# Graph network kernel: the reverse scatter-adds hold one tile back and send it in front of the next group

**Profile.** The page is one execution under the profiler, slowest core; times in us unless marked ns, Lnnn a source line. Parts: engine busy times, 40 slices in busy tenths (PEclk is TensorE's granted clock), DMA queues, the critical chain, the costliest instruction groups (busy, mean ns, idle before and its releaser), DMA issues.

```text
span 6874.1 us, 120647 instructions
## 1 busy us (share of the span) xinstructions
PE 4502.4 (65%) x24175; PEld 3132.1 (46%) x24175; DVE 3865.4 (56%) x9150; ACT 2485.7 (36%) x5008; POOL 4676.9 (68%) x4342
## 2 busy tenths in 40 slices
PE   5651776776888666665777774556888887887000
PEld 4431666665555333333444443444554555665000
DVE  6662998887444544443444444997444445999000
ACT  6650554554444111111111112444555554555000
POOL 7771776776765566665666667776776776775777
PEclk9995887887999766667888885556999998888555
DMA  4449776776777444444665665997776776887111
GB/s 106 103 103 45 210 211 188 208 209 186 218 216 209 89 68 67 69 69 79 122 124 118 124 120 140 272 269 230 210 209 189 210 210 194 247 250 231 47 45 41
DMA packets 1434301, 1075.02 MB, mean 156 GB/s; under 512 B 906178, under 2 KB 1087746, under 8 KB 1434204
## 3 DMA queue, kind: packets, MB, share of 16 engines
q1 hardware_dynamic: 1107820, 931.20, 44.9%
q0 software_dynamic: 225920, 141.24, 15.2%
q10 hardware_dynamic: 100464, 1.61, 3.1%
HBM read 710.83 MB, written 391.04 MB: 160 GB/s over the span
## 4 chain that ended last, share of the span: by engine, by line
POOL 40%; issue 20%; DMA 13%; DVE 11%; PE 10%; ACT 2%; ACTq 1%; DVEq 1%; SPq 1%; POOLq 0%
POOL stack L683 16%; POOL V L675 7%; POOL T L675 7%; POOL got L683 6%; DMA T<-summed,idx_sum 5%; DMA V<-summed,idx_sum 5%; POOL out_rows L663 4%; PE bank L712 3%; DVE key L1479 2%; DVE nres L1416 2%; PE bank L875 2%; PE bank L809 1%; ACTq L975 1%; PE bank L864 1%; ACT summed L1054 1%
## 5 line engine op out<-in xcount | busy, mean ns | idle before, releaser
L786 PE MATMUL bank<-eye,stack 128*128 128x128 f32 x2744 | 518.1, 321 | 823.3 <-DVE stack L1294 234.8
L1479 DVE TENSOR_TENSOR_SCAN key<-side,key,bank 64x512 f32<-64x512 f32 x686 | 870.4, 1269 | 275.0 <-PE bank L884 253.3
L683 POOL DMA_INDIRECT stack<-G,idx_src_own x784 | 765.0, 976 | 317.9 <-issue 264.4
L683 POOL DMA_INDIRECT stack<-T,idx_src_own x784 | 748.9, 955 | 289.1 <-issue 289.1
L675 POOL DMA_INDIRECT V<-summed,idx_sum x392 | 623.9, 1592 | 380.6 <-ACT summed L1054 263.4
L675 POOL DMA_INDIRECT T<-summed,idx_sum x392 | 621.7, 1586 | 362.1 <-ACT summed L1054 239.4
L786 PEld LDWEIGHTS bank<-eye,stack 128*128 128x128 f32 x2744 | 357.1, 163 | 926.9 <-issue 926.2
L1335 DVE TENSOR_TENSOR_SCAN back<-side,back,bank 64x512 f32<-64x512 f32 x196 | 249.3, 1272 | 909.1 <-PE bank L772 896.4
L911 PE MATMUL bank<-wide,brows 128*68 128x512 f32 (+7 forms) x1568 | 730.8, 632 | 0.0
L1054 ACT COPY summed<-bank 128x272 f32<-128x272 f32 (+1 forms) x196 | 74.3, 379 | 1593.5 <-DMA V<-summed,idx_sum 824.0
L1003 ACT ACTIVATE wide_n<-bank 128x512 f32<-128x512 f32 x686 | 412.1, 601 | 486.0 <-PE bank L796 477.5
(11 more groups left out here) (251 smaller groups left out, 9895.6 us busy)
## 6 DMA issues: line engine op xcount, KB each, us to landing
side<-same_d SPq DMA_DIRECT2D x784, 128.0 KB
T<-nres SPq DMA_DIRECT2D x294, 256.0 KB
nrows<-T SPq DMA_DIRECT2D x294, 256.0 KB
src_rows<-src_d SPq DMA_DIRECT2D x196, 256.0 KB
shared<-T SPq DMA_DIRECT2D x196, 256.0 KB
G<-nres SPq DMA_DIRECT2D x196, 256.0 KB
nrows<-G SPq DMA_DIRECT2D x196, 256.0 KB
T<-res SPq DMA_DIRECT2D x294, 128.0 KB
```

The costliest lines, as they stand in the source:

```text
L683: pool.indirect_dma_start(into[q][:, j, 0:w], None, table[p.fwd], bass.IndirectOffsetOnAxis(idx_all[p.fwd_idx][:, cols[j]], 0)).then_inc(g ...
L786: last = T.transpose(tile_of(bank[b][0:width, :], j), stack[q][:, j, 0:width], eye[:, :])
L1479: V.tensor_tensor_scan(key[b][0:D, :], side[q][:, :], a, key[1 - b][0:D, EG - 1:EG], p.agg[0], p.agg[1]).then_inc(s["agg_ready"].sem, 1)
```

**Timings so far.**

- time, median of 3 runs: 6920.45 us (6918.22 to 6924.61)
- profiled execution: time, span: 6875.85 us, 6874.1 us
- busy: PE, DVE, ACT, POOL: 4502.4, 3865.4, 2485.7, 4676.9 us
- mean granted TensorE clock: 0.792
- scatters of r1 (V), 392: begin at 2259.0, the last at 3212.7 us
- scatters of r2 (T2), 392: begin at 3238.7, the last at 4196.5 us

**Task.**

```python
def _graphconv_left(x, s, d, n):
    deg = jnp.maximum(segment_sum(ones_like(s), s, num_segments=n), 1.0)
    msg = (x / deg[:, None])[s]
    return segment_sum(msg, d, num_segments=n)

def _sage_layer(x, s, d, n, W, b, use_activation):
    h = concatenate([x, _graphconv_left(x, s, d, n)], axis=1) @ W + b
    return relu(h) if use_activation else h

x = _sage_layer(x, src, dst, n, W1, b1, True)
x = _sage_layer(x, dst, src, n, W2, b2, True)     # adds rows by src: stage r1
x = _sage_layer(x, usrc, udst, n, W3, b3, False)  # both ways: stages r2 and l2c
```

**Modification.** The first tile of each group isn't scattered with its group. Its sources' rows in the next group are added to it, if it holds the row that is scattered for its source, and it is scattered in front of the next group's three other tiles, under a semaphore of its own (`added_first`). `match` compares each tile with the later tiles of its group and with the first tile of the group before; for that, DVE marks the rows of a first tile that keep their source (`rep_col`, `rep_eye`), and a product with ones on PE spreads the marks over all partitions (`turn_reps`). The kept row of a source is now the last one instead of the first. Each stage ends with a tail that scatters the last held tile. The two PSUM banks of the node product in r2 become one.

```diff
...
-            return dict(load_rows=6, load_side=6, load_nodes=6, load_resid=3, receive=4, turn=4, scan=3, match=2,
+            return dict(load_rows=6, load_side=5, load_nodes=6, load_resid=3, receive=4, turn=4, scan=3, match=2,
...
+        starts = [max(k, 1) * P for k in range(ET)]
+        lengths = [EG + P - a for a in starts]
+        equal = [[wide[:, b * sum(lengths) + sum(lengths[:k]):][:, 0:lengths[k]] for k in range(ET)] for b in two]
+        first_equal = [wide[:, 2 * sum(lengths) + q * P:][:, 0:P] for q in ring]
...
-            return bank[7 if p.hidden else 6 + b]
+            return bank[7 if p.hidden else 6 if p.rev else 6 + b]
...
-                        paced(sp, sp_pace, s["equal_ready"].after(ph, g - RING))
+                        paced(sp, sp_pace, s["equal_ready"].after(ph, g - RING + 1))
...
-                        pool.wait_ge(added, 16 * (COLS * rev_ph.index(ph) + ET * (g + 1)))
-                        for j in range(ET):
+                        r = rev_ph.index(ph)
+                        pool.wait_ge(added_first, 16 * (GROUPS * r + g + 1))
+                        if g:
+                            pool.indirect_dma_start(
+                                table[p.rev_sum], bass.IndirectOffsetOnAxis(idx_all["sum"][:, at + ET:at + ET + 1], 0),
+                                summed[b][:, 3 * w:4 * w], None, compute_op=ALU.add).then_inc(added_first, 16)
+                        pool.wait_ge(added, 16 * 3 * (GROUPS * r + g + 1))
+                        for j in range(1, ET):
                             pool.indirect_dma_start(
                                 table[p.rev_sum], bass.IndirectOffsetOnAxis(idx_all["sum"][:, at + j:at + j + 1], 0),
-                                summed[b][:, j * w:(j + 1) * w], None, compute_op=ALU.add).then_inc(added, 16)
+                                summed[b][:, (j - 1) * w:j * w], None, compute_op=ALU.add).then_inc(added, 16)
+                        if g == GROUPS - 1:
+                            pool.wait_ge(tail_summed, r + 1)
+                            pool.wait_ge(added_first, 16 * (GROUPS * r + g + 2))
+                            pool.indirect_dma_start(
+                                table[p.rev_sum], bass.IndirectOffsetOnAxis(idx_all["sum"][:, 0:1], 0),
+                                summed[1 - b][:, 3 * w:4 * w], None, compute_op=ALU.add).then_inc(added_first, 16)
...
-                        pe.wait_ge(*s["nbiased" if p.node_bias else "nres_ready"].after(ph, g - 2))
+                        pe.wait_ge(*s["nbiased" if p.node_bias else "nres_ready"].after(ph, g - (1 if p.rev else 2)))
...
-                    for k in reversed(range(ET)):
-                        cols = slice(0, (k + 1) * P)
-                        last = T.matmul(bank[3][0:w, cols], brows[b][:, k, 0:w], equal[b][:, k, cols], start=k == ET - 1,
-                                        stop=k == 0, skip_group_check=True)
+                    begins = isinstance(g, int) and g == 0
+                    for k in range(ET):
+                        last = T.matmul(bank[3][0:w, starts[k] - P:EG], brows[b][:, k, 0:w], equal[b][k], start=k == 0,
+                                        stop=begins and k == ET - 1, skip_group_check=True)
+                    if not begins:
+                        last = T.matmul(bank[3][0:w, 3 * P:EG], brows[1 - b][:, 0, 0:w], first_equal[(q - 1) % RING],
+                                        start=False, stop=True, skip_group_check=True)
                     last.then_inc(s["deduped"].sem, 1)
+                def turn_reps(gr, p=p, ph=ph):
+                    b = gr.q % 2
+                    pe.wait_ge(*s["rep_ready"].after(ph, gr.n))
+                    settle(pe, pe_pace)
+                    T.matmul(bank[7][:, 0:P], ones[:, :], rep_eye[b][:, :], start=True,
+                             stop=True).then_inc(s["rep_turned"].sem, 1)
...
-                        run_skewed(pe, ((a["last"], turn_last), (a["dedupe"], dedupe), (a["back"], turn_back),
-                                        (a["turn"], turn), (a["combine_nodes"], combine_nodes),
+                        run_skewed(pe, ((a["last"], turn_last), (a["match"], turn_reps), (a["dedupe"], dedupe),
+                                        (a["back"], turn_back), (a["turn"], turn), (a["combine_nodes"], combine_nodes),
                                         (a["turn_nodes"], turn_nodes)))
+                        r, w = rev_ph.index(ph), width[p.rev_sum]
+                        pe.wait_ge(*s["dedup_ready"].after(ph, GROUPS - 1))
+                        T.matmul(bank[3][0:w, 3 * P:EG], brows[1][:, 0, 0:w], first_equal[(GROUPS - 1) % RING], start=True,
+                                 stop=True).then_inc(tail_deduped, 1)
+                        pe.wait_ge(tail_ready, r + 1)
+                        pe.wait_ge(*s["summed_ready"].after(ph, GROUPS - 1))
+                        T.transpose(bank[4][:, 3 * w:4 * w], dedup_t[0][0:w, 3 * P:EG],
+                                    eye[0:w, 0:w]).then_inc(tail_turned, 1)
...
-                    act.wait_ge(*s["deduped"].after(ph, g - 2))
+                    act.wait_ge(*s["deduped"].after(ph, g - 1))
...
-                    act.wait_ge(added, 16 * (COLS * rev_ph.index(ph) + ET * g))
+                    r = rev_ph.index(ph)
+                    act.wait_ge(added, 16 * 3 * (GROUPS * r + g))
+                    act.wait_ge(added_first, 16 * (GROUPS * r + g))
...
-                        last = V.tensor_scalar(equal[b][:, k, 0:(k + 1) * P], src_row[q][:, 0:(k + 1) * P],
-                                               src_f[:, span(at * ET + k, 1)], None, ALU.is_equal)
+                        V.tensor_scalar(equal[b][k][:, 0:EG - starts[k]], src_row[q][:, starts[k]:EG],
+                                        src_f[:, span(at * ET + k, 1)], None, ALU.is_equal)
+                    V.tensor_scalar(first_equal[q], src_row[q][:, 0:P], src_f[:, span(at * ET, 1)], None,
+                                    ALU.is_equal).then_inc(s["equal_main"].sem, 1)
+                    if ph == "r1":
+                        V.tensor_tensor(dup[:, 3, :], spare[:, :], idx_all["src_own"][:, cols],
+                                        ALU.subtract).then_inc(s["spare_off"].sem, 1)
+                        dve.wait_ge(*s["equal_main"].after(ph, g))
+                        masked = [a[:, :, :].rearrange("p j d -> p (j d)") for a in nrows]
+                        V.scalar_tensor_tensor(out=masked[0][:, 0:P], in0=first_equal[q], scalar=1.0, in1=later[:, 0:P],
+                                               op0=ALU.mult, op1=ALU.mult, accum_out=dup[:, 1, 0:1])
+                        V.scalar_tensor_tensor(out=masked[0][:, P:EG], in0=equal[b][0][:, 0:EG - P], scalar=1.0,
+                                               in1=later[:, P:EG], op0=ALU.mult, op1=ALU.mult, accum_out=dup[:, 0, 0:1])
+                        for k in range(1, ET):
+                            last = V.scalar_tensor_tensor(
+                                out=masked[k][:, 0:EG - starts[k]], in0=equal[b][k][:, 0:EG - starts[k]], scalar=1.0,
+                                in1=later[:, 0:EG - starts[k]], op0=ALU.mult, op1=ALU.mult, accum_out=dup[:, 0, k:k + 1])
+                        last.then_inc(s["dup_main"].sem, 1)
+                    dve.wait_ge(*s["rep_turned"].after(ph, g))
+                    settle(dve, dve_pace)
+                    for k in range(ET):
+                        last = V.scalar_tensor_tensor(
+                            out=equal[b][k][:, EG - starts[k]:], in0=src_row[(q - 1) % RING][:, 0:P],
+                            scalar=src_f[:, span(at * ET + k, 1)], in1=bank[7][:, 0:P], op0=ALU.is_equal, op1=ALU.mult,
+                            accum_out=dup[:, 2, k:k + 1])
                     last.then_inc(s["equal_ready"].sem, 1)
                     if ph == "r1":
-
-                        V.tensor_tensor(dup[:, 1, :], spare[:, :], idx_all["src_own"][:, cols],
-                                        ALU.subtract).then_inc(s["spare_off"].sem, 1)
+                        dve.wait_ge(*s["dup_main"].after(ph, g))
                         dve.wait_ge(*s["equal_ready"].after(ph, g))
-                        for k in range(ET):
-                            last = V.scalar_tensor_tensor(
-                                out=nrows[k][:, :, :].rearrange("p j d -> p (j d)")[:, 0:(k + 1) * P], in0=equal[b][:, k, 0:(k + 1) * P], scalar=1.0,
-                                in1=before[:, (ET - 1 - k) * P:EG], op0=ALU.mult, op1=ALU.mult,
-                                accum_out=dup[:, 0, k:k + 1])
-                        last.then_inc(s["dup_found"].sem, 1)
+                        V.tensor_reduce(dup[:, 4, :], dup[:, 0:3, :].rearrange("p a k -> p k a"), AX.X,
+                                        ALU.add).then_inc(s["dup_found"].sem, 1)
                         dve.wait_ge(*s["dup_found"].after(ph, g))
```

(57 more changed lines are left out.)

**Predicted.** PE and DVE were taken to set about 8.3 us a group: 196 x (9.65 - 8.3) = 265 us saved, some 5 us lost to tails, giving 6,660 us, range 6,540 to 6,790 us.

**Outcome.** Run time went down by 4.0%.

| | before | with the change |
|---|---|---|
| time, median of 4 runs | 6922.53 us (6918.22 to 6928.79) | 6648.42 us (6617.51 to 6674.55) |
| ratio | | 0.960, 95% interval 0.955 to 0.965 |
| profiled execution: time, span | 6875.85, 6874.1 us | 6632.26, 6630.2 us |
| stage r1, first scatter to last | 953.7 us | 797.5 us |
| stage r2, first scatter to last | 957.8 us | 823.1 us |

The change saves 274 us (6922.53 - 6648.42). In the two profiled executions the scatters of the two stages end 286 us sooner after their first one (2259.0 to 4196.5 us before, 2299.2 to 3951.1 us after); the execution of before that was profiled happened to be 45 us under its median, and its first scatter came 40 us earlier.

What follows compares the result with a forecast made beforehand.

Steps and rivals of the forecast that it cites:

- The main cause: GpSimd in both reverse stages: the held tile's 1.56 us scatter plus 0.30 us of issue covers the 1.5 us of landing.
- The floor of 7.4 us a group: GpSimd alone in both reverse stages could run a group in 4 x (1.56 + 0.30) = 7.4 us.
- The 5 us that the prediction allowed for the two tails: End of both reverse stages: some 5 us lost to the added tails.
- The step that failed: Both reverse stages: PE and DVE, not GpSimd, set about 8.3 us a group, against 9.65 us before.
- PE's terms: Wider dedupe, 1.9 us, and turning marks, about a quarter: 8.8 and 9.4 us a group, under that with more full clock.
- 3 us with waits: DVE, first stage: four 128-wide products, one mask product, small steps and waits add about 3 us, making 7.6 to 8 us.
- The other side: PE at low clock, marks loop with DVE running serially: 10 us a group, kernel about 6,990 us; chance of slower 0.08.

**Why the prediction was right in its number and wrong in one step.**

**The main cause, as predicted.** The prediction said that GpSimd, which had to wait for a group's four scatters to land before the next group's first, would hide that landing (the time from a scatter's start until its rows are in the table) behind the scatter of the held tile, one of a group's four, which is sent with the next group. It does. A group took 9.7 and 9.8 us before and 8.1 and 8.4 us with the change in the two stages, and the kernel 6648.42 us instead of 6922.53 us. With the one wait moved, so that the held tile too waited for the landing and all the added work stayed, the kernel took 7067.65 us. So issuing the held tile during the landing is worth 419 us, 2.1 us in each of 196 groups; in that run all else that the change brings cost 145 us (7067.65 - 6922.53), and what shows of it are later landings, 4.6 us in the second stage instead of 3.1 us.

**The floor of 7.4 us a group** was right: four issues of 1.56 us and four gaps of 0.30 us. Groups without a late landing took 7.6 to 7.7 us. The 5 us that the prediction allowed for the two tails don't show: in either stage the last held tile started 0.30 us after the scatter ahead of it.

**The step that failed: who takes the group from 7.4 us to 8.3 us.** The prediction named PE and DVE, with 8.3 us a group between them. The size was near (8.1 and 8.4 us), but the reason was not theirs, so the total came near (6,660 against 6648.42 us) in part by luck. GpSimd's waits for DVE and ScalarE were 23.6 us over both stages and those for scatters still landing 171.5 us.

The last tile of a group, which landed 3.1 us after its start before the change, needs 4.5 to over 5 us in the slow groups: those in which SyncE's train of loads and stores, 0.5 to 1 MB a group, is on the DMA engines just then (in the second stage it took 0.8 of their time there, against 0.1 in the groups that land in 3.2 us).

With the loads held until GpSimd starts a group's first tile, the median landing was 3.2 us in the first stage and 3.6 us in the second, and the kernel took 6533.17 us, 7.7 and 7.8 us a group with PE's and DVE's work unchanged. With the loads held about a microsecond longer, the second stage's landings went to 4.2 us and the stage from 767.6 to 810.8 us. Over all three holds that were tried the second stage shows the same order: where the train left 4.4, 3.8 and 2.9 us ahead of the last tile's start, that tile landed 3.3, 3.6 and 4.2 us after it (medians). The Trainium skill (DMA: Bandwidth & Descriptors, section "Queues, rings and completion order") says that each DMA engine goes round the queues that have work for it, a packet at a time; the traces agree in so far as a landing of 3.2 us became one of about 5 us when the other queue was busy, but no run here shows the order of the packets.

The late landings were not foreseen because there were few of them before: the median was 3.1 us throughout, and 9 of 194 groups landed after 3.7 us or more, against 101 of 194 with the change. What moved is the train. SyncE's loads are released by DVE's compare, which was what SyncE waited for longest (937 us in 188 waits). In the second stage the train sat half a microsecond ahead of the group's first tile for the first 300 us, and with the third tile from there on. Why it moved isn't shown. A shorter group isn't the reason: with the held tile waiting for the landing too, the second stage's groups took 10.9 us, more than before, and 89 of 97 still landed late, 4.6 us in the median. The change also lets a group's loads go one compare later and gives the compare more work; neither was tried alone.

**PE's terms.** The prediction added 2.4 us a group to PE at the old clocks, which made 8.8 and 9.4 us, and expected a higher clock to bring that down to about 8.3 us. It brought it down much further: the granted clock rose from 0.69 to 0.85 and from 0.82 to 0.96, and PE's busy time a group went from 6.4 to 6.3 us and from 7.0 to 7.1 us. Those levels are means of stretches at 2.4 and 1.2 GHz. PE may not be far from a limit of its own: in the fast stretch of the second stage, 3130 to 3430 us, it was busy 91% of the time at a granted clock of 1.00. DVE gained 2.0 us of busy time in the first stage, where 3 us with waits were said; at 6.6 us a group it stayed under the scatters.

**The other side.** The case of 10 us a group, PE at its low clock and one after the other with DVE, didn't come. Stages of 10.2 and 10.9 us a group came only with the landing no longer hidden.

What stays open: no run with the landing hidden put the train fully on the third tile in every group, so the price of the worst place is read only from groups in which it fell there by itself (8.8 to 9.4 us). What moves the train is open too.

**What to carry to other kernels.**

When an engine waits for its own scatters to land, give it independent work of about the landing's length to issue in between; here a scatter of 1.56 us covers the 1.5 us that the one before it still needs to land. Then look at where the other queues' bulk transfers fall: a latency that is now just hidden comes back if a train of loads lands on it, and the train's place can be set by what its issuing engine waits for, which was worth another 115 us here (6648.42 to 6533.17). A time that comes out as forecast doesn't show that its reason holds: read what the pacing engine waited for.

**What the runs showed of the hardware that was not expected.**

GpSimd's indirect scatters run behind its instruction stream. An increment that stands behind the second of three scatters released SyncE's load together with the first one, more than 3 us before that second scatter ended. How far ahead the stream can run wasn't measured.

A scatter that had to wait for a landing starts 0.27 us or 0.78 us after it. It was 0.27 us where the held tile's scatter stood ahead of the wait, and 0.78 us before the change, with the held tile waiting too, and with an increment put between the wait and the scatter. The 0.5 us, at most 100 us over 196 groups, are part of the change's gain; the kernel with that increment took 51 us more than the one that had it two scatters later (6584.38 against 6533.17 us). Why the 0.5 us go away wasn't tested.
